# A state-space stage whose banks hold two states and half of the times

### What is the reference?

```python
def _L1_attn_ref(x, conv_w, conv_b, xproj_w, dtproj_w, dtproj_b, A_log, D_skip):
    D_MODEL, D_STATE, D_CONV, DT_RANK = (512, 16, 4, 128)
    ...                                     # u_bld: causal convolution of x, 4 taps
    x_dbl = jnp.einsum('bld,ed->ble', u_bld, xproj_w)
    dt = x_dbl[..., :r]
    Bm = x_dbl[..., r:r + n]
    Cm = x_dbl[..., r + n:]
    delta = jax.nn.softplus(jnp.einsum('blr,dr->bld', dt, dtproj_w) + dtproj_b)
    A = -jnp.exp(A_log)
    deltaA = jnp.exp(delta[..., None] * A)
    deltaBu = delta[..., None] * Bm[:, :, None, :] * u_bld[..., None]

    def step(h, inp):
        dA, dBu, c = inp
        h = dA * h + dBu
        y = jnp.einsum('bdn,bn->bd', h, c)
        return (h, y)
    ...                                     # scan over the times from h = 0
    y = jnp.transpose(ys, (1, 0, 2)) + u_bld * D_skip
    return y
```

### Which lines change?

One loop step now serves two states, `2q` and `2q + 1`. A bank holds 256 times of one channel block for both states: all four time blocks go by diagonals, and one product of the turned tile with the two states' diagonals side by side (256 columns) writes one time block of both. ScalarE's copies of the scaled tile are gone; it makes eight diagonals a pair, for the next pair, between the exponentials of the current one. The scans are of 256 times; the second of a chain starts from the last column of the first. `h`, `dA` and `hC` have one buffer for each state of the pair, where they had one for each of two states in turn. GpSimd's products go by channel halves (first two blocks of both states, then the last two), and its work for the next row is spread in halves between them. Further changed lines only renumber semaphores.

```diff
-    SCALED = 2
+
+    PAIRS, HT = ALL // 2, T // 2
...
-        bd = [sb(f"v_bd{s}", [P, NT - SCALED, P], stack=st) for s in range(2)]
-        scaled = [sb(f"v_sc{s}", [P, SCALED, C], stack=st) for s in range(2)]
+        bd = [sb(f"v_bd{s}", [P, NT, 2, P], stack=st) for s in range(2)]
...
-                for m in range(ALL):
-                    b, n = m // NS, m % NS
-                    pool.wait_ge(v_ring[m % RING], ZERO + m // RING * 16 + 16)
-                    if m >= 2:
-                        pool.wait_ge(v_y, ZERO + m - 1)
+
+                FIRST_BESIDE = {(4, 1): [(delta_of, 0)], (5, 0): [(delta_of, 1), (product, 0)], (5, 1): [(product, 1)]}
+                BESIDE = {(3, 0): [(delta_of, 0)], (3, 1): [(delta_of, 1)], (4, 0): [(product, 0)], (4, 1): [(product, 1)]}
+                for q in range(PAIRS):
+                    b, i = q // (NS // 2), q % (NS // 2)
                     for half in range(2):
-                        two = slice(half * 2, half * 2 + 2)
-                        pool.wait_ge(v_h, ZERO + m * NC + half * 2 + 2)
-                        pool.tensor_tensor(hC[m % 2][:, two, :], h[m % 2][:, two, :],
-                                           ring[m % RING][:].rearrange("p (o t) -> p o t", o=1).to_broadcast([P, 2, T]),
-                                           ALU.mult).then_inc(v_hc, 1)
-                    if m == 3:
+                        two = halves[half]
+                        for n in range(2):
+                            m = 2 * q + n
+                            if half == 0:
+                                pool.wait_ge(v_ring[m % RING], ZERO + m // RING * 16 + 16)
+                                if q:
+                                    pool.wait_ge(v_y, ZERO + m - 1)
+                            pool.wait_ge(v_h, ZERO + q * 16 + half * 8 + 7 + n)
+                            pool.tensor_tensor(hC[n][:, two, :], h[n][:, two, :],
+                                               ring[m % RING][:].rearrange("p (o t) -> p o t", o=1).to_broadcast([P, 2, T]),
+                                               ALU.mult).then_inc(v_hc, 1)
+                        if b + 1 < NB:
+                            for what, j in (BESIDE if b else FIRST_BESIDE).get((i, half), []):
+                                what(b + 1, j)
+                    if q == 1:
                         gated(NB - 1)
-                    if b + 1 < NB and n == (6 if b else 10):
-                        delta_of(b + 1)
-                    elif b + 1 < NB and n == (7 if b else 11):
-                        product(b + 1)
...
-                def fill(m, c):
-
-                    k = m * NC + c
-                    if m % NS == 0 and c == 0:
-                        pe.wait_ge(v_wf, ZERO + use_no["du", m // NS, NT - 1] + 1)
+                def fill(q, c, half):
+
+                    k = q * 2 * NC + c * 2 + half
+                    if q % (NS // 2) == 0 and c == half == 0:
+                        pe.wait_ge(v_wf, ZERO + use_no["du", q // (NS // 2), NT - 1] + 1)
                     if c == 0:
-                        pe.wait_ge(v_bd, ZERO + m + 1)
+                        pe.wait_ge(v_bd, ZERO + q * NT + half * 2 + 2)
                     if k >= FILLS:
-                        pe.wait_ge(v_h, ZERO + k - FILLS + 1)
-                    for tt in range(NT):
-                        there = ps_d[k % FILLS][:, tt * P:tt * P + P]
-                        if tt < SCALED:
-                            pe.transpose(there, scaled[m % 2][:, tt, c * P:c * P + P], ident[:])
-                        else:
-                            mm = pe.matmul(there, duT[m // NS % 2][:, tt, c * P:c * P + P], bd[m % 2][:, tt - SCALED, :],
-                                           start=True, stop=True)
+                        pe.wait_ge(v_h, ZERO + 2 * (k - FILLS + 1))
+                    bank = ps_d[k % FILLS][:].rearrange("p (n t x) -> p n t x", n=2, t=2)
+                    for tt in range(2):
+                        mm = pe.matmul(bank[:, :, tt, :], duT[q // (NS // 2) % 2][:, half * 2 + tt, c * P:c * P + P],
+                                       bd[q % 2][:, half * 2 + tt, :, :], start=True, stop=True)
                     mm.then_inc(v_f, 1)
...
-                    for n in range(NS):
-                        m = b * NS + n
-                        fill(m, 0)
-                        fill(m, 1)
-                        if m >= 2:
-                            add_up(m - 2)
-                        if n == 2:
-                            skip(b)
-                        fill(m, 2)
-                        for use in planned(b, n, 0):
-                            prepare(*use)
-                        fill(m, 3)
-                        for use in planned(b, n, 1):
-                            prepare(*use)
+                    for i in range(NS // 2):
+                        q = b * (NS // 2) + i
+                        for c in range(NC):
+                            for half in range(2):
+                                fill(q, c, half)
+                                if q and half == 0 and c >= 2:
+                                    add_up(2 * q - 4 + c)
+                                    if i == 1 and c == 3:
+                                        skip(b)
+                                if c % 2:
+                                    for use in planned(b, 2 * i + c // 2, half):
+                                        prepare(*use)
...
+                def diagonals(q, tt):
+                    b, i = q // (NS // 2), q % (NS // 2)
+                    if tt == 0:
+                        if i == 0:
+                            act.wait_ge(v_wf, ZERO + use_no["bt", b, 0] + 1)
+                        if q >= 2:
+                            act.wait_ge(v_f, ZERO + (q - 1) * 2 * NC)
+                    for n in range(2):
+                        ins = act.activation(bd[q % 2][:, tt, n, :], ident[:], ACT.Copy,
+                                             scale=bT[b % 2][:, tt, 2 * i + n:2 * i + n + 1])
+                    ins.then_inc(v_bd, 1)
+
                 def row(b):
-                    act.wait_ge(v_wf, ZERO + use_no["du", b, NT - 1] + 1)
-                    for n in range(NS):
-                        m = b * NS + n
-                        if m >= 2:
-                            act.wait_ge(v_f, ZERO + (m - 1) * NC)
-                        for tt in range(SCALED):
-                            act.activation(scaled[m % 2][:, tt, :], duT[b % 2][:, tt, :], ACT.Copy,
-                                           scale=bT[b % 2][:, tt, n:n + 1])
-                        for tt in range(SCALED, NT):
-                            ins = act.activation(bd[m % 2][:, tt - SCALED, :], ident[:], ACT.Copy,
-                                                 scale=bT[b % 2][:, tt, n:n + 1])
-                        ins.then_inc(v_bd, 1)
-                        for use in planned(b, n - 1, 0):
-                            take(*use)
-                        if n == 0:
+                    for i in range(NS // 2):
+                        q = b * (NS // 2) + i
+                        if i == 0:
                             act.wait_ge(v_dl, ZERO + b + 1)
-                        if m >= 2:
-                            act.wait_ge(v_h, ZERO + (m - 1) * NC)
                         for c in range(NC):
-                            act.activation(dA[m % 2][:, c, :], delta[b % 2][:, c, :], ACT.Exp, scale=A[:, c, n:n + 1]
-                                           ).then_inc(v_da, 1)
-                        for use in planned(b, n - 1, 1):
-                            take(*use)
-                        if m == 2:
+                            n = 2 * i - 1 + c // 2
+                            if c % 2 == 0:
+                                for use in planned(b, n, 0):
+                                    take(*use)
+                            if q:
+                                act.wait_ge(v_h, ZERO + (q - 1) * 16 + c * 4 + 4)
+                            for j in range(2):
+                                act.activation(dA[j][:, c, :], delta[b % 2][:, c, :], ACT.Exp,
+                                               scale=A[:, c, 2 * i + j:2 * i + j + 1]).then_inc(v_da, 1)
+                            if q + 1 < PAIRS:
+                                diagonals(q + 1, c)
+                            if c % 2 == 0:
+                                for use in planned(b, n, 1):
+                                    take(*use)
...
-                    for n in range(NS):
-                        m = b * NS + n
-                        if m >= 2:
-                            dve.wait_ge(v_hc, ZERO + 2 * m - 2)
+                    for i in range(NS // 2):
+                        q = b * (NS // 2) + i
                         for c in range(NC):
-                            k = m * NC + c
-                            dve.wait_ge(v_da, ZERO + k + 1)
-                            dve.wait_ge(v_f, ZERO + k + 1)
```

(43 more changed lines are left out.)

### What does the profiler show before the change?

The page is one execution under the profiler, slowest core; times in us unless marked ns, Lnnn a source line. Parts: engine busy times, 40 slices in busy tenths (PEclk is TensorE's granted clock), DMA queues, the critical chain, the costliest instruction groups (busy, mean ns, idle before and its releaser), DMA issues. The chain is left out here.

```text
span 2461.6 us, 34193 instructions
## 1 busy us (share of the span) xinstructions
PE 2098.5 (85%) x11722; PEld 1178.2 (48%) x11723; DVE 1633.8 (66%) x2169; ACT 1065.0 (43%) x2036; POOL 599.3 (24%) x411
## 2 busy tenths in 40 slices
PE   0579998986799978989989999967989989599777
PEld 0245554543363435545545555643645656354333
DVE  8699999993133116878878882126657869747755
ACT  1266666663120003434434442214868879533221
POOL 0000000000111721010010000056667889600000
PEclk9989999996899999999999999987889989889889
DMA  2513040311200536264263232166111112310001
GB/s 98 201 44 138 26 138 27 121 31 39 106 1 5 205 120 210 94 220 161 94 216 128 96 98 72 60 208 175 31 36 36 45 39 58 102 50 16 17 0 51
DMA packets 115049, 222.38 MB, mean 90 GB/s; under 512 B 11760, under 2 KB 28656, under 8 KB 114928
## 3 DMA queue, kind: packets, MB, share of 16 engines
q1 hardware_dynamic: 95216, 152.58, 18.7%
q0 software_dynamic: 19712, 68.17, 8.0%
HBM read 140.89 MB, written 79.82 MB: 90 GB/s over the span
## 5 line engine op out<-in xcount | busy, mean ns | idle before, releaser
L1793 DVE TENSOR_TENSOR_SCAN v_h<-v_dA,bank 128x512 f32<-128x512 f32 x256 | 293.6, 1203 | 100.0 <-PE bank L1580 73.3
L1484 POOL TENSOR_TENSOR v_hC<-v_h,v_c 128x1024 f32<-128x1024 f32 x128 | 300.3, 2368 | 87.1 <-DVE v_h L1793 66.5
L1200 PE MATMUL bank<-wg,xgT 128*128 x640 | 211.9, 475 | 28.4 <-DMA wd<-in_WdT 28.4
L1221 PE MATMUL bank<-wd,hT 128*128 (+1 forms) x480 | 221.3, 596 | 9.2 <-DVE hT L1295 9.2
L1206 PE MATMUL bank<-wu,xgT 128*128 x640 | 202.9, 460 | 0.0
L1200 PEld LDWEIGHTS bank<-wg,xgT 128*128 128x128 f32 x640 | 125.0, 196 | 123.1 <-issue 74.9
L1711 ACT ACTIVATE v_dA<-v_delta,v_A 128x512 f32<-128x512 f32 x256 | 163.4, 711 | 0.7
L655 ACT ACTIVATE prob<-bank,nmax 128x128 f32<-128x128 f32 (+3 forms) x256 | 131.5, 530 | 41.8 <-DVE nmax L731 41.8
L1257 ACT ACTIVATE xgT<-bank 128x512 f32<-128x512 f32 x80 | 47.8, 597 | 233.2 <-PE bank L1193 233.2
L169 POOL TENSOR_TENSOR wka_p<-wka_eu,wka_f 128x512 f32<-128x512 f32 x28 | 36.8, 1316 | 436.3 <-ACT wka_eu L164 436.3
L1206 PEld LDWEIGHTS bank<-wu,xgT 128*128 128x128 f32 x640 | 115.7, 191 | 51.4 <-issue 0.7
(11 more groups left out here) (343 smaller groups left out, 4201.6 us busy)
## 6 DMA issues: line engine op xcount, KB each, us to landing
Xe_scratch<-zeros SPq DMA_DIRECT2D x16, 1280.0 KB, 11.6
xg<-Xe_scratch SPq DMA_DIRECT2D x80, 256.0 KB, 2.8
Ye_scratch<-ys SPq DMA_DIRECT2D x80, 256.0 KB, 2.0
v_c<-C_scratch SPq DMA_DIRECT2D x64, 256.0 KB, 3.2
wg<-in_WgT POOLq DMA_DIRECT2D x16, 704.0 KB, 5.7
wu<-in_WuT POOLq DMA_DIRECT2D x16, 704.0 KB, 7.1
wkb_f<-in_f SPq DMA_DIRECT2D x32, 256.0 KB, 2.8
wd<-in_WdT POOLq DMA_DIRECT2D x16, 512.0 KB, 7.7
```

The costliest lines, as they stand in the source:

```text
L1200: mm = pe.matmul(ps_g[p][:, 0:I], xgT[p][:, c, :], wg[:, bass.ds(par * GW + c * I, I)], start=c == 0, stop=c == NC - 1)
L1221: mm = pe.matmul(ps_y[:], hT[p][0:w, j, :], wd[0:w, bass.ds(par * DW + j * C, C)], start=j == 0, stop=j == len(IJ) - 1)
L1484: pool.tensor_tensor(hC[m % 2][:, two, :], h[m % 2][:, two, :], ring[m % RING][:].rearrange("p (o t) -> p o t", o=1).to_broadcast([P, 2, T ...
L1793: dve.tensor_tensor_scan(h[m % 2][:, c, :], dA[m % 2][:, c, :], ps_d[k % FILLS][:], 0.0, ALU.mult, ALU.add).then_inc(v_h, 1)
```

### How long did it take before?

| What | us |
|---|---|
| median of the runs | 2462.71 |
| the profiled execution: its time / its span | 2463.2 / 2461.6 |
| TensorE busy | 2098.5 (85%) |
| VectorE busy | 1633.8 (66%) |
| ScalarE busy | 1065.0 (43%) |
| GpSimd busy | 599.3 (24%) |
| 256 scans of the rows, L1793: busy / idle before them | 293.6 / 100.0, of it 73.3 until a fill (L1580) |
| 128 products with C, L1484: busy / idle before them | 300.3 / 87.1, of it 66.5 until a scan |

### What was expected?

The prediction took TensorE to set the first three state-space rows and VectorE's scans the last; 42 us of added passes less 24 returned plus 6 for scans gave about 24 us slower, taken as 20: 2482 us, range 2450 to 2512.

### Did it help?

Slower: a run takes 1.8% more time than it did.

The changed kernel takes 2505.69 us (median of four runs, 2505.19 to 2507.63) against 2463.05 us before: a ratio of 1.0178, 95% interval 1.0164 to 1.0191, about 43 us slower. Its profiled execution has a span of 2503.8 us.

What follows compares the result with a forecast made beforehand.

Steps and rivals of the forecast that it cites:

- The list of terms: Four state-space rows: 42 us of added TensorE work, 24 us returned, 6 us for halved scans in the last row.
- TensorE's passes: First three rows: wider products add 13 to 15 us of TensorE work a row, about 42 us in all.
- what comes back: First three rows: no ScalarE tile copies, diagonals ready a pair ahead, better TensorE clock; 8 us a row, 24 in all.
- the scans of the last row: Last row: halving the scans costs about 0.1 us on each of 64 scans, 6 us.
- TensorE's added passes less the return from ScalarE's relief and a better clock: First three rows, which TensorE sets: 42 us of added work less 24 us returned, 18 net.
- TensorE idles less, so its clock comes nearer to 1.00: First three rows: less TensorE idle time should raise its granted clock from 0.92 towards 1.00, part of the 24 us returned.
- The last row is set by the scans, and halving them adds 6 us: Last row: VectorE's scans run without a gap, nineteen in 21.19 us; halving adds about 0.1 us on each of 64.
- The sum: Over the four rows: 42 - 24 + 6, about 24 us slower, taken as 20 us.
- a larger return: A lean towards more than 24 us coming back in the first three rows, so 24 us slower was taken as 20.

### Why the prediction had the direction and missed the size

The changed kernel is 43 us slower, where the prediction took 20. The main cause, which the prediction did not have: half of the loss is an order on GpSimd. The change spreads GpSimd's additions and products for the next row between its products of the current one, and in rows 1 and 2 their last piece then comes behind the states 8 and 9, where it came behind state 7; in row 0 it stays behind state 11. TensorE turns that product at its place for state 10 and waits there in rows 1 and 2, 18.2 us in two waits. With this work moved earlier, and nothing else, the changed kernel fell from 2505.69 to 2483.67 us, from 1.0178 to 1.0089 of the kernel before, and VectorE's idle time until a fill fell from 103.5 to 82.3 us; with it moved later in the kernel before, that one rose by 0.42%.

Point by point:

- *The list of terms: TensorE's passes, what comes back, the scans of the last row.* This is the step that failed. The list has no term for GpSimd, whose work for the next row the change reorders, and so puts its price at nothing. The order could be read: the last product is behind pair 4 in GpSimd's program, and the kernel turns it in pair 5 on TensorE, which fills up to three banks ahead of the scans. The missing term is about 22 us.
- *TensorE's added passes less the return from ScalarE's relief and a better clock: 42 less 24 us, 18 net over the first three rows.* The diagonals alone, put into the kernel before, cost 0.95%, 23 to 25 us, 4.2 us of it in the last row, where the prediction had nothing for TensorE. In the changed kernel, with GpSimd's work earlier, leaving out one product in four, so that TensorE passes as many columns as before, brought back 10 to 12 us, and nothing in row 0 (142.8 us, 141.3 with all products). So the passes do cost time, but in the changed kernel less than the 42 us that they were put at, and not the same in each row; the return of 24 us was not measured apart.
- *TensorE idles less, so its clock comes nearer to 1.00.* In rows 1 to 3 of the changed kernel it did not: 0.96, 0.92 and 0.96 against 0.97, 0.93 and 0.98 before; only in row 0 did it rise, from 0.89 to 0.94. The 0.92 from which the prediction started was that of a stretch with the end of row 0 in it, and the stretch that had 1.00 was the one in which TensorE was busy for less, 75 of 85 us against 98 of 105, so that its own rows did not bear the reason out. After the wait of 10.25 us the granted clock stood at 0.50, the level of 1.2 GHz, for the next 5 us. With the waits gone the clock of rows 1 and 2 was 1.00 and 0.97. The Trainium skill, page "TensorE: Matmul & The Clock Gate", section "What's actually happening", calls the slow clock the default, which activity releases; the trace agrees, with 1.00 in the busy stretch before the wait and 0.50 behind it. The slow stretch is the likely reason that rows 1 and 2 fell by 10.6 and 9.2 us with the waits gone, where VectorE had stood still for 8.4 and 8.6; it was not tried apart.
- *The last row is set by the scans, and halving them adds 6 us.* The nineteen scans by which the prediction showed this begin in row 2, but the last row has its own run without a gap, 54 scans in 60.56 us:

```profile
2066.11 60.56 DVE L1793 TENSOR_TENSOR_SCAN v_h<-v_dA,bank 128x512 f32<-128x512 f32 x54 [1.08 <-PE bank L1580]
```

  With one product in four left out and GpSimd's work earlier, the scans of that row follow each other almost without a gap and it is 79.9 us against 73.2: 6.7 us, some 5.6 of it the scans alone, as forecast. In the change as it is, the row is 82.9 us; VectorE's waits for a fill in it are 4.5 us, where they are 2.1 with the product left out and were 1.1 before. TensorE, with four passes of 256 columns a bank, is there about as slow as the scans. The Trainium skill, page "VectorE: DVE Perf Modes", section "The TRN2 errata — SBUF-src ops pay a fixed extra latency per instruction", has a cost per instruction that many small tiles pay again and again. The trace agrees: sixteen scans of 256 times, all from zero, take 9.35 us where eight of 512 took about 9.0 at their pace of 1.115; with every second one from a column, sixteen take 9.84. That is about 0.04 us for each scan cut in two, where the prediction had some 50 ns, and 0.06 for the start from a column.
- *The sum.* It came to 24 and was rounded down to 20 in the hope of a larger return. What is left without GpSimd's order is 0.89%, about 22 us, so the sum was near the truth for the terms that it had. That was in part luck: leaving TensorE's added columns out gave back 10 to 12 us, neither 42 nor the 18 net of the return, and what then stayed was about 11 us and not the 6 of the scans, so that errors of both signs met. The rounding went the wrong way.

What stays open: with TensorE's columns as before and GpSimd's work earlier, the four rows are 15.5 us longer in the trace than before (about 11 us by the times of the runs), 6.7 of it in the last row. VectorE's waits for a fill are as before in that kernel, 72.8 against 73.3 us, so the longer scans, which all rows have, are the likely source of the rest too: the prediction had them at nothing in the first three rows. How it is divided between them, the two sums of a pair that now stand close together on TensorE, and differences in the clock was not tried.

### What carries over to other kernels?

When a change moves work of an engine that is not the bottleneck, look for who consumes that work, at which place of the consumer's own program, and how far ahead the consumer runs; an in-order engine that meets such a wait stops everything behind it. Here half of the slowdown was in moving a few helper operations by up to two states. Work taken off an engine with slack need not pay for work put on a busier one: ScalarE fell from 327 to 286 us busy in the stage, and yet with the diagonals alone in the kernel before, which have this relief and TensorE's added passes, the time rose by 23 to 25 us.

### What did the runs show of the hardware?

A float32 product into a bank gave nothing for being wider. With all blocks by diagonals in the kernel before, 32 passes of 128 columns took 3.77 us in the last row, 0.12 us each; in the changed kernel 8 passes of 256 columns, with half as many weight loads, took 1.92 us there, 0.24 us each: the time went with the columns. Behind a wait of 10.25 us TensorE's granted clock was 0.50 for a further 5 us. And a scan that starts from a tile's column, 723 against 662 ns for 256 times, cost little where TensorE's fills came hardly faster than the scans: with all scans from zero the sixteen of a pair fell from 9.84 to 9.35 us, half of that became a longer wait for a fill, and the last row kept its length, 81.6 against 81.9 us.
